# Cross-attention and feed-forward on eight cores: norm weights behind the first q, an epsilon that carries a norm's scale, an earlier split, and zero products ahead of the last turns

## The chip, the cores and the metric

One Trainium2 chip, eight cores. Each core takes one batch row (256 tokens of x, 1601 tokens of context); the weights are repeated on every core, and the cores don't talk to each other. The time is device microseconds of the slowest core.

## The reference, cut to what matters

```python
h = layernorm(x)                                   # 256 x 256 per batch row
q = rmsnorm((h @ Wq) by head, eps) * gq            # 16 heads of 128
k = rmsnorm((ctx @ Wk) by head, eps) * gk          # 1601 rows
x = x + softmax(q @ k.T / sqrt(128)) @ (ctx @ Wv) @ Wo
h = layernorm(x)
# bitlinear: rmsnorm, rows quantised to 8 bits by their largest magnitude, ternary weights
h = layernorm(gelu(silu(bitlinear(h, w1, b1)))) * ln_g + ln_b
x = x + bitlinear(h, w2, b2)
```

The RMS norm of q is mean(q²) over a head's 128 numbers plus eps = 1e-5, under a root. A factor r in front of q comes out of it as q·r / sqrt(r²·mean(q²) + eps) = q / sqrt(mean(q²) + eps / r²); for the layer norm in front, 1/r² is the row's variance plus eps.

## The kernel before, in words

Every engine has a program of its own, written out by hand; semaphores order them, and each engine works through its list in order. Products in 32-bit precision are made of three bf16 products (upper by upper, upper by lower, lower by upper parts; lines 1110 to 1114), so each operand is split: ScalarE copies the upper part, VectorE subtracts it (`lower`, line 669).

**The head.** SyncE starts the loads in the order x, Wq's first quarter, the context turned (two pieces), Wk's first quarter, and the rest behind; ScalarE's queue starts the two norm weights once x is there (lines 609 to 611). TensorE begins with 16 products of zeros (line 1319), then works off the list `BEFORE` (line 69): both halves of xln turned, q's first four heads for both tiles, five tiles of k, the first turn of q (two heads), a tile of k, the first pass of q through Wk ("wk"), two tiles of k. VectorE: `x_normed` (line 722) makes the layer norm of x with an inverse root of nine small instructions (`rsqrt`, line 697); then per entry of the list it makes lower parts, and between them, in an order written out in lines 1001 to 1019, the lower parts of cT (the turned context, in three pieces: `cT_lower`, line 671, tiles 0 to 4, 5 to 7, 8 to 12) and of Wk, the norm weights' products (`scales_and_guard`, line 684: gq times gk as a column, and a guard for the exponentials), q's inverse roots (`q_scales`, line 759) and the first multiply of q by them (`normalise_first`, line 774). ScalarE sums q's and k's squares (line 470), copies q's turn scaled by the weights' column (`turn_upper`, line 477, which waits for that column), and makes the exponentials. GpSimd splits Wq's first quarter once xln is made (line 428), then WkT's, then multiplies the second pair of heads once k's first scales are there.

**The middle.** 104 steps (eight pairs of heads times 13 context tiles): scores, exponentials, weighted sums, with the other projections planned between them (`AT`, line 71).

**The tail.** The feed-forward part in two tiles of 128 rows. `ffn_front` (line 907) centres and quantises a tile on VectorE, the two tiles' instructions alternating (`both`, line 1030); TensorE turns and multiplies it (`ffn_turn1`, `ffn_up`); then tanh and gelu on ScalarE, the norm, y and its largest magnitude (`ffn_y`, line 966), quantisation (`quantise_right` on ScalarE, the left part of tile 1 on VectorE), turns (`ffn_turn2`, line 1286), products (`ffn_down`), the last scale (`ffn_scale2`, line 983) and the output (`ffn_out`). `keep_busy` (line 1311) issues products of zeros whose result nobody reads: 8 ahead of the first turns, 8 behind the products of `ffn_up`.

## Time and profile before

| | us |
|---|---|
| median of the runs (lowest) | 274.61 (273.96) |
| the profiled execution | 274.69 |
| its span, first to last instruction of the slowest core (core 5) | 272.9 |
| spans of the other cores | 269.3 to 272.2 |
| TensorE, VectorE, ScalarE busy in the span | 238.4, 225.7, 215.1 |

A row of a timeline gives the start in us, the duration, the engine, the line, the operation, what it writes and reads with its form, and in brackets how long the engine had stood idle before it and what ended that. DVE is VectorE, ACT ScalarE, PE TensorE, PEld its weight loads, POOL GpSimd, SP SyncE. Matmuls are pipelined, so their durations overlap.

### The profile page before, as it was taken

What the parts mean: (1) busy time and instruction counts of PE and PEld (TensorE: products, weight loads), DVE (VectorE), ACT (ScalarE), POOL (GpSimd) and SP (SyncE); (2) the same over time, 40 slices, a digit from 0 to 9 for tenths busy, and PEclk for the clock granted to TensorE, in tenths of its full rate; (3) what the DMA queues carried; (4) which work ended last, traced back from release to release, by engine and by line L of the source; (5) the groups of instructions that cost most, each with busy time, mean ns of one, the idle gap of its engine ahead of it and who ended that gap; (6) DMA issues with size and microseconds to landing.
All of it is one profiled execution on the core that took longest, in us unless ns stands there. A gap on an engine that the chain in (4) does not pass through costs nothing.

```text
span 272.9 us, 4242 instructions; the slowest of 8 cores (269.3 to 272.9 us)
## 1 busy us (share of the span) xinstructions
PE 238.4 (87%) x1176; PEld 115.6 (42%) x1176; DVE 225.7 (83%) x513; ACT 215.1 (79%) x753; POOL 10.6 (4%) x21
## 2 busy tenths in 40 slices
PE   8847699999899999999899999999999999946044
PEld 2313244443455445444454445455555445412022
DVE  3547959999789767699698797899999989898984
ACT  1573799999968899899869968889799996617572
POOL 2210500000000000000000000000000000000200
PEclk9995999999999999999999999999999999997755
DMA  6899960000000000000000001920000000000001
GB/s 146 180 294 327 314 191 23 1 2 0 1 4 0 0 0 4 0 0 5 0 0 0 2 1 48 319 97 0 0 4 0 1 2 0 0 0 0 1 0 38
DMA packets 5892, 13.69 MB, mean 50 GB/s; under 512 B 429, under 2 KB 2926, under 8 KB 5358
## 3 DMA queue, kind: packets, MB, share of 16 engines
q1 hardware_dynamic: 5582, 13.31, 16.5%
q10 hardware_dynamic: 288, 0.13, 0.4%
q8 instruction: 9, 0.15, 0.2%
q14 instruction: 13, 0.11, 0.1%
HBM read 13.17 MB, written 0.26 MB: 49 GB/s over the span
## 4 chain that ended last, share of the span: by engine, by line
PE 67%; DVE 13%; ACT 10%; DMA 6%; issue 4%; DVEq 0%; ACTq 0%
PE bank L1112 19%; PE bank L1114 18%; PE bank L1113 18%; ACT squares_out L470 5%; DMA g_rows<-in_gk 4%; PE bank L1266 4%; ACT p_f L526 3%; PE bank L1192 2%; DMA x_res<-in_x 1%; DVE p_lo L669 1%; PE bank L1173 1%; DVE p_f L937 1%; PE bank L1152 1%; PE bank L1151 1%; PE bank L1155 1%
## 5 line engine op out<-in xcount | busy, mean ns | idle before, releaser
L526 ACT ACTIVATE p_f<-bank,guard,rk 128x256 f32<-128x256 f32 (+1 forms) x208 | 108.7, 598 | 18.8 <-PE bank L1114 17.7
L669 DVE TENSOR_TENSOR p_lo<-p_f 128x512 bf16<-128x512 f32 (+1 forms) x92 | 64.3, 699 | 18.1 <-ACT p_f L526 16.8
L470 ACT ACTIVATE squares_out<-bank 128x128 bf16<-128x128 f32 x224 | 60.9, 341 | 1.2 <-PE bank L1114 1.1
L845 DVE TENSOR_TENSOR acc<-acc,p_f 128x512 f32<-128x512 f32 (+1 forms) x88 | 60.0, 682 | 1.6 <-ACT p_f L526 0.7
L470 ACT ACTIVATION_READ_ACCUMULATOR squares_out<-bank 128x1 f32 x224 | 54.8, 274 | 0.0
L1114 PE MATMUL bank<-qp_hi,cT_lo 128*128 128x512 bf16 (+1 forms) x104 | 39.3, 378 | 0.0
L1113 PE MATMUL bank<-qp_lo,cT_hi 128*128 128x512 bf16 (+1 forms) x104 | 39.3, 378 | 0.0
L1112 PE MATMUL bank<-qp_hi,cT_hi 128*128 128x512 bf16 (+1 forms) x104 | 39.3, 377 | 0.0
L1112 PE MATMUL bank<-p_f,c_hi 128*128 128x512 bf16 (+1 forms) x92 | 35.7, 388 | 0.7 <-ACT o_f L442 0.5
L1114 PE MATMUL bank<-p_f,c_lo 128*128 128x512 bf16 (+1 forms) x92 | 35.6, 387 | 0.0
L1113 PE MATMUL bank<-p_lo,c_hi 128*128 128x512 bf16 (+1 forms) x92 | 34.7, 377 | 0.0
L1112 PE MATMUL bank<-wk_f,cT_hi 128*128 128x512 bf16 x52 | 20.7, 397 | 4.7 <-issue 2.5
L1114 PE MATMUL bank<-wk_f,cT_lo 128*128 128x512 bf16 x52 | 20.4, 392 | 0.0
L1113 PE MATMUL bank<-wk_lo,cT_hi 128*128 128x512 bf16 x52 | 20.0, 384 | 0.0
L1113 PEld LDWEIGHTS bank<-qp_lo,cT_hi 128*128 128x128 bf16 (+1 forms) x104 | 10.1, 97 | 15.6 <-issue 3.6
L1112 PEld LDWEIGHTS bank<-qp_hi,cT_hi 128*128 128x128 bf16 (+1 forms) x104 | 10.2, 98 | 13.8 <-issue 2.6
L1114 PEld LDWEIGHTS bank<-qp_hi,cT_lo 128*128 128x128 bf16 (+1 forms) x104 | 10.1, 97 | 12.3
L869 DVE SCALAR_TENSOR_TENSOR x_res<-bank,rec,x_res 128x256 f32<-128x256 f32 x32 | 13.9, 476 | 0.6 <-PE bank L1114 0.5
L1114 PEld LDWEIGHTS bank<-p_f,c_lo 128*128 128x128 bf16 (+1 forms) x92 | 8.8, 96 | 11.9
L1297 PE MATMUL bank<-identb,f_q 128*128 128x128 bf16 x16 | 2.0, 308 | 13.3 <-ACT f_q L596 12.2
L1112 PEld LDWEIGHTS bank<-p_f,c_hi 128*128 128x128 bf16 (+1 forms) x92 | 8.9, 97 | 9.9 <-ACT o_f L442 1.4
L1113 PEld LDWEIGHTS bank<-p_lo,c_hi 128*128 128x128 bf16 (+1 forms) x92 | 8.9, 97 | 9.0 <-issue 0.3
(190 smaller groups left out, 357.7 us busy)
## 6 DMA issues: line engine op xcount, KB each, us to landing
wq_all<-in_Wq SPq DMA_DIRECT2D x4, 512.0 KB, 13.5
wo_f<-in_Wo SPq DMA_DIRECT2D x1, 2048.0 KB, 17.0
wk_f<-in_Wk SPq DMA_DIRECT2D x4, 256.0 KB, 8.7
wvT<-in_WvT SPq DMA_DIRECT2D x1, 1024.0 KB, 11.3
wq_all<-in_w1T SPq DMA_DIRECT2D x1, 1024.0 KB, 7.2
wq_all<-in_w2T SPq DMA_DIRECT2D x1, 1024.0 KB, 10.2
ctx_f<-in_ctx SPq DMA_DIRECT2D x1, 768.0 KB
wkT_f<-in_WkT SPq DMA_DIRECT2D x1, 768.0 KB, 9.1
```

The source lines that it names most:

```text
L470: ins = act.activation(squares_out[:, n % 2, h], src[:, h], ACT.Square, accum_out=sums[:, j:j + 1])
L526: e = act.activation(p_f[0:rows, t, q], bank[0:rows, s, q], ACT.Exp, scale=rk[0:rows, g, at + j:at + j + 1], bias=guard[0:rows, 1:2])
L669: dve.tensor_tensor(dst, src, hi, ALU.subtract).then_inc(made, 1)
L845: dve.tensor_tensor(acc[0:rows, u % 2, :], a, p_f[0:rows, t, :], ALU.add).then_inc(added, 1)
L869: ins = dve.scalar_tensor_tensor(out=x_res[:, c % QT, :], in0=bank[:, bank_at(i), j * DIM:(j + 1) * DIM], scalar=rec[:, u % 2, c:c + 1], i ...
L937: dve.scalar_tensor_tensor(out=f_a[:, t, cols], in0=bank[:, UP_BANK[t][c], :], scalar=f_s1[:, t:t + 1], in1=b1_bc[:, cols], op0=ALU.mult, ...
L1112: pe.matmul(dst, a_hi, b_hi, start=start, stop=False)
L1113: pe.matmul(dst, a_hi, b_lo, start=False, stop=False)
L1114: return pe.matmul(dst, a_lo, b_hi, start=False, stop=stop)
L1151: pe.matmul(dst, xlnT_hi[:, k, rows], wq_hi[:, k, cols], start=(k == 0), stop=False)
L1192: last = pe.matmul(dst[:, a * DIM:(a + 1) * DIM], wvT[:, h * C:(h + 1) * C], wo_f[:, h, :], start=True, stop=True)
L1266: last = pe.matmul(dst, ctx_f[0:rows, t, :], p_f[0:rows, t, :], start=start, stop=stop)
```

## The change

Five edits. On VectorE, the norm weights' products and the guard (`scales_and_guard`) come behind q's first scales and the first multiply instead of ahead of them. The layer norm in front is only centred: its inverse root goes, and q's epsilon becomes a column, eps times (variance plus eps), so that `q_scales` has one instruction per tile instead of one for both. The third piece of cT is split ahead of the first qp_lo instead of behind it. In the tail, tile 1's first quantisation moves from VectorE to ScalarE (`quantise_second`), and the last scale is made between the quantisation's instructions and ahead of tile 0's output. On TensorE, 14 products of zeros, released by tile 0's y, stand ahead of that tile's turn, and 5 ahead of tile 1's.

```diff
@@ -54,7 +54,7 @@
     CT_COLS = ((0, CT_TILES * P), (CT_TILES * P, NT * P))
     CT_CUTS = (CT_TILES, 8, NT)
     BANK_O, JOB_BANKS = 4, (5, 6, 7)
-    BUSY = (8, 8)
+    BUSY = (8, 8, 14, 5)
     WARM_UP = 16
     IDLE_WORK = {("q", 0, 0): 2, ("turn", 0, 0): 3, ("scores", 0, 0): 1}
@@ -185,7 +185,7 @@
         n2q, rq, nq = sb("n2q", [P, G4, QT * 4]), sb("rq", [P, G4, QT * 4]), sb("nq", [P, QT * 4])
         n2k, rk, nk = sb("n2k", [P, G4, NT * 4]), sb("rk", [P, G4, NT * 4]), sb("nk", [P, NT * 4])
         ln_st, ln_mv = sb("ln_st", [P, QT, 6]), sb("ln_mv", [P, QT, 2])
-        ln_v, ln_r, ln_t = sb("ln_v", [P, QT]), sb("ln_r", [P, QT]), sb("ln_t", [P, QT])
+        ln_v = sb("ln_v", [P, QT])
         qf = sb("qf", [P, QT, W])
         qT_hi, qT_lo = sb("qT_hi", [P, 2, W], BF16), sb("qT_lo", [P, 2, W], BF16)
         qp_hi, qp_lo = sb("qp_hi", [P, 3, W], BF16), sb("qp_lo", [P, 3, W], BF16)
@@ -298,6 +298,7 @@
         f_q2_made, f_turned2 = by_tile("f_q2_made"), by_tile("f_turned2")
         f_q2T_made = by_tile("f_q2T_made")
         f_down_done, f_biased, f_out_made = by_tile("f_down_done"), by_tile("f_biased"), by_tile("f_out_made")
+        x_scale_made, x_scaled = sem("x_scale_made"), sem("x_scaled")
         f_mean_made, f_varied = by_tile("f_mean_made"), by_tile("f_varied")
         f_scale_made, f_scaled, f_q2b_made = by_tile("f_scale_made"), by_tile("f_scaled"), by_tile("f_q2b_made")
@@ -559,6 +560,14 @@
                     act.activation(wT[:, k * F:(k + 1) * F], w, ACT.Sign, bias=round_down[:, 0:1]).then_inc(w_ternary, 1)
                     yield
+            def quantise_second():
+                act.wait_ge(x_scale_made, 1)
+                act.activation(xln[:, 1, :], xln[:, 1, :], ACT.Identity, scale=f_f1[:, 1:2], bias=round_up[:, 0:1]).then_inc(x_scaled, 1)
+                act.wait_ge(x_scaled, 1)
+                act.activation(f_q1[:, 1, :], xln[:, 1, :], ACT.Identity, bias=round_down[:, 0:1]).then_inc(f_q1_made[1], 1)
             def q1_turned(t):
                 act.wait_ge(f_turned1[t], 1)
                 copy(f_q1T[:, t].rearrange("p k q -> p (k q)"), bank_bf16(TURN1_BANK[t])[:, 0:KC * P]).then_inc(f_q1T_made[t], 1)
@@ -631,6 +640,7 @@
                 if n < ROUND_AT or n % 2 == 0:
                     next(sums, None)
             act.activation(warm[:], guard[:, 1:2], ACT.Gelu)
+            quantise_second()
             for t in range(QT):
                 q1_turned(t)
             for c in range(FH):
@@ -728,11 +738,9 @@
                 for t in range(QT):
                     ins = dve.bn_aggr(ln_mv[:, t, :], ln_st[:, t, :])
                 yield from link(ins)
-                yield from link(dve.tensor_scalar(ln_v[:], ln_mv[:, :, 1], ROOT_ROOM, EPS * ROOT_ROOM, ALU.mult, ALU.add))
-                yield from rsqrt(ln_r[:], ln_v[:], ln_t[:])
                 for t in range(QT):
-                    dve.tensor_scalar(xln[:, t, :], x_res[:, t, :], ln_mv[:, t, 0:1], ln_r[:, t:t + 1],
-                                      ALU.subtract, ALU.mult).then_inc(xln_made, 1)
+                    dve.tensor_scalar(xln[:, t, :], x_res[:, t, :], ln_mv[:, t, 0:1], None, ALU.subtract).then_inc(xln_made, 1)
+                yield from link(dve.tensor_scalar(ln_v[:], ln_mv[:, :, 1], EPS * ROOT_ROOM, EPS * EPS * ROOT_ROOM, ALU.mult, ALU.add))
             def x_lower(i, t):
                 dve.wait_ge(xT_hi_made, t + 1)
@@ -758,8 +766,12 @@
             def q_scales(g):
                 q_summed(g)
-                yield from link(dve.tensor_scalar(n2q[:, g, :], n2q[:, g, :], ROOT_ROOM / D, EPS * ROOT_ROOM, ALU.mult, ALU.add))
+                for t in range(QT):
+                    c = slice(4 * t, 4 * t + 4)
+                    ins = dve.tensor_scalar(n2q[:, g, c], n2q[:, g, c], ROOT_ROOM / D, ln_v[:, t:t + 1], ALU.mult, ALU.add)
+                yield from link(ins)
                 yield from rsqrt(rq[:, g, :], n2q[:, g, :], nq[:])
                 dve.sem_inc(rq_made, 1)
@@ -916,10 +928,13 @@
                 yield from link(dve.tensor_reduce(f_am1[:, col], xln[:, t, :], AX.X, ALU.max, apply_absolute_value=True))
                 yield from link(dve.tensor_scalar(f_f1[:, col], f_am1[:, col], 1.0 / 127.0, QEPS * EPS / 127.0, ALU.mult, ALU.max))
                 yield from link(dve.reciprocal(f_f1[:, col], f_f1[:, col]))
-                for ins in quantise(f_q1[:, t, :], xln[:, t, :], xln[:, t, :], f_f1[:, col]):
-                    if ins is not None:
-                        ins.then_inc(f_q1_made[t], 1)
-                    yield
+                if t:
+                    dve.sem_inc(x_scale_made, 1)
+                else:
+                    for ins in quantise(f_q1[:, t, :], xln[:, t, :], xln[:, t, :], f_f1[:, col]):
+                        if ins is not None:
+                            ins.then_inc(f_q1_made[t], 1)
+                        yield
             def ffn_scale1(t):
@@ -1003,19 +1018,19 @@
                 if JOBS[i] == ("x", QT - 1, 0):
                     cT_lower(0)
                     wk_lower0()
-                    whole(scales_and_guard())
                 elif JOBS[i] == ("q", QT - 1, 0):
                     whole(q_scales(0))
                     normalise_first()
+                    whole(scales_and_guard())
                 elif JOBS[i] == ("k", 1, 0):
                     cT_lower(1)
                 elif JOBS[i] == ("turn", 0, 0):
                     early = k_scales(0, K_PART, 0)
                     for _ in range(6):
                         next(early)
+                    cT_lower(2)
                 elif JOBS[i] == ("wk", 0, 0):
                     whole(early)
-                    cT_lower(2)
                     c_upper(0, C_CUT)
             def front_and_scale(t):
@@ -1099,9 +1114,11 @@
             whole(both(ffn_root(0), ffn_mean(1)))
             whole(both(ffn_y(0), ffn_centre(1)))
             whole(both(ffn_root(1), ffn_scale2(0)))
-            whole(ffn_y(1))
+            last = ffn_y(1)
+            for _ in range(3):
+                next(last)
+            whole(both(last, ffn_scale2(1)))
             ffn_out(0)
-            whole(ffn_scale2(1))
             ffn_out(1)
@@ -1342,6 +1359,9 @@
                     ffn_up(t, c)
             keep_busy(BUSY[1], BUSY_BANK[1])
             for t in range(QT):
+                if t == 0:
+                    pe.wait_ge(f_y_made[0], 1)
+                keep_busy(BUSY[2 + t], BUSY_BANK[1])
                 ffn_turn2(t)
                 ffn_down(t)
```

## Rows read from the trace of the kernel before

**Rows 1.** The page, chain that ended last: shares of the span by engine.

```profile
PE 67%; DVE 13%; ACT 10%; DMA 6%; issue 4%; DVEq 0%; ACTq 0%
```

**Rows 2.** Timeline of core 5, head, VectorE: start us, duration us, what.

```profile
16.73 1.06 DVE L689 TENSOR_TENSOR g_rows<-g_rows 128x128 f32<-128x128 f32 x1 [4.67 <-DMA g_rows<-in_gk]
...
19.03 0.16 DVE L762 TENSOR_SCALAR n2q<-n2q 128x8 f32<-128x8 f32 x1
...
19.23 0.17 DVE L700 TENSOR_SCALAR nq<-n2q 128x8 int32<-128x8 int32 x1
...
21.84 0.68 DVE L747 TENSOR_REDUCE n2k<-sq 128x4 f32<-128x512 f32 x1
```

**Rows 3.** Timeline of core 5, head: TensorE's turn of x, ScalarE's last square of q.

```profile
8.02 0.73 PE L1163 MATMUL bank<-ident,xln 128*128 128x128 f32 x4 [0.76 <-DVE xln L734]
...
14.12 0.27 ACT L470 ACTIVATION_READ_ACCUMULATOR squares_out<-bank 128x1 f32 x1
```

**Rows 4.** Core 5, tail: a stretch (busy us by engine, PEclk the granted clock), then the timeline.

```profile
258.00:272.00 14.00, 5.78 (x32) 3.61 (x32) 10.43 (x40) 7.30 (x12) 0.00 (x0) 0.50 0.05 18
...
244.99 3.53 PE L1283 MATMUL bank<-wT,f_q1T 128*128 128x512 bf16 x8
...
248.31 1.99 PE L1314 MATMUL bank<-zeros,identb 128*128 128x512 bf16 x8
...
255.86 1.28 DVE L970 SCALAR_TENSOR_TENSOR p_f<-p_f,f_z,wk_f 128x1024 f32<-128x1024 f32 x1
...
262.50 1.04 PE L1297 MATMUL bank<-identb,f_q 128*128 128x128 bf16 x8 [12.20 <-ACT f_q L596]
...
265.07 0.20 ACT L587 ACTIVATION_READ_ACCUMULATOR p_f<-p_f 128x1 f32 x1
...
266.87 1.01 PE L1297 MATMUL bank<-identb,f_q 128*128 128x128 bf16 x8 [1.11 <-DVE f_q L905]
...
268.23 1.87 PE L1308 MATMUL bank<-wT,wk_lo 128*128 128x256 bf16 x8 [0.35 <-ACT wk_lo L442]
...
270.20 0.48 DVE L995 SCALAR_TENSOR_TENSOR xln<-bank,f_s,x_res 128x256 f32<-128x256 f32 x1 [1.07 <-PE bank L1308]
```

**Rows 5.** Timeline of core 1, head: TensorE, ScalarE and VectorE.

```profile
11.11 0.39 PE L1151 MATMUL bank<-wq_all,xlnT_hi 128*128 128x512 bf16 x1 [1.88 <-DMA wq_all<-in_Wq]
...
16.58 0.27 ACT L470 ACTIVATION_READ_ACCUMULATOR squares_out<-bank 128x1 f32 x1
...
15.72 0.29 DVE L689 TENSOR_TENSOR g_rows<-g_rows 128x128 f32<-128x128 f32 x1 [1.43 <-DMA g_rows<-in_gk]
...
20.70 0.68 DVE L747 TENSOR_REDUCE n2k<-sq 128x4 f32<-128x512 f32 x1
...
25.04 0.69 DVE L669 TENSOR_TENSOR qp_lo<-bank,qp_hi 128x512 bf16<-128x512 f32 x1 [0.41 <-ACT qp_hi L442]
```

**Rows 6.** Timeline of core 5 around cT's third piece.

```profile
26.86 0.69 DVE L669 TENSOR_TENSOR qp_lo<-bank,qp_hi 128x512 bf16<-128x512 f32 x1 [1.06 <-ACT qp_hi L442]
...
28.42 1.04 POOL L415 TENSOR_TENSOR qf<-qf,rq 128x512 f32<-128x512 f32 x1 [10.78 <-DVEq L772]
28.50 1.31 DVE L676 CAST cT_hi<-wT 128x640 bf16<-128x640 f32 x1 [0.21 <-DVE rk L708]
...
30.59 0.55 DVE L809 CAST c_hi<-ctx_f 128x768 bf16<-128x768 f32 x1
...
30.77 0.39 PE L1112 MATMUL bank<-wk_f,cT_hi 128*128 128x512 bf16 x1 [2.10 <-issue]
...
31.64 0.60 ACT L463 ACTIVATE sq<-bank 128x512 f32<-128x512 f32 x1 [1.74 <-PE bank L1114]
```

**Rows 7.** Timeline of core 5, first quantisation: VectorE and ScalarE.

```profile
243.55 0.35 DVE L904 TENSOR_SCALAR xln<-xln,f_f 128x256 f32<-128x256 f32 x1
...
244.55 0.72 ACT L442 ACTIVATE f_q1T<-bank 128x256 bf16<-128x256 bf16 x2 [5.76 <-PE bank L1276]
```

**Rows 8.** The cores: span and mean granted clock.

```profile
core 1: 271.1 us, clock 0.960
```

## The prediction

> **What bounds the kernel now.** I read the chain of waits first. TensorE carries 67% of it [rows 1], so from about 42 us to 236 us the kernel is a row of products, and only what moves the start of that row, or lies behind its end, can pay. The change touches just these: the first 40 us and the last 30 us. I therefore read the timelines of both ends, engine by engine, on the slowest core (core 5, span 272.9 us, 274.69 us with the 1.8 us around it), and then the same stretch on the other cores, because the time is that of the slowest of eight. The profiled execution stands at the median of the runs shown (274.61 us).
>
> In the head VectorE waits 4.67 us for the norm weights and only then, in its queue's order, makes q's scales, though q's squares have long been summed [rows 2, 3]. In the tail TensorE runs at a granted clock of 0.50, that is 1.2 GHz, after a long idle stretch [rows 4].
>
> **The change, part by part.**
>
> *1. Norm weights behind q.* VectorE works from 16.73 us (weights land) to 21.84 us without a gap: 2.30 us for the weights' products and guard, then 2.81 us for q's scales and the first multiply [rows 2]. All that follows on it (two sums of k, the second piece of cT, qT_lo) starts at 21.84 us. q's squares are complete at 14.39 us (14.12 plus 0.27) [rows 3]. Put first, q's part lies in the wait, and 2.81 us leave the path if the squares are ready by 16.73 - 2.87 = 13.86 us (2.81 plus one more small instruction, 0.06 us, because the epsilon is now per row). They are 0.5 us short of that; the next edit has to give it. What is late next is the weights themselves: qT_hi on ScalarE still waits for them.
>
> *2. The first norm's scale carried into q's epsilon.* It removes ten small instructions of the kind of q's scales, which come 0.20 us apart (19.03, 19.23 us and on) [rows 2]: some 2.0 us. But TensorE waited only 0.76 us for xln [rows 3]; ahead of that it was still in its warm-up products. So 0.76 us of the 2.0 can appear, none where the weights of q land late. With it the squares are ready at 13.6 us, and part 1 is worth its full 2.8 us on core 5. Bounds: 2.3 us (nothing from this edit) to 2.8 us. GpSimd waits for xln too and then splits Wq; it gains the same and no more than the load allows. The 0.06 us for q's three later groups lie in VectorE's filling work.
>
> *On another core it is otherwise.* On core 1 the first product of q waited 1.88 us for Wq and its squares were ready at 16.85 us (16.58 plus 0.27), after the norm weights at 15.72 us [rows 5]. There the old order hid the weights' products in the wait for the squares and the new one puts them behind: 16.85 + 2.87 + (2.30 less the 0.77 us by which its first multiply took 1.06 instead of 0.29 us [rows 2, 5]) = 21.25 us, against 20.70 us before [rows 5]. It loses 0.55 us; with the slow multiply it would lose 1.3 us.
>
> *3. cT's third piece sooner.* TensorE stands 2.10 us until this piece is split, and ScalarE then 1.74 us for the squares that hang on it; ScalarE is what ends last from there to 40 us, so 1.74 us is the most it gives [rows 6]. The price: a cast and a subtraction now stand ahead of qp_lo in VectorE's queue. The cast took 1.31 us beside GpSimd's multiply of q, and a larger one 0.55 us [rows 6]; by the latter the cast is 0.46 us, and the subtraction by qp_lo's 0.69 us for 512 columns 0.86 us: 1.3 us together, 2.2 us with the slow cast. GpSimd's multiply waits for k's scales, which now come behind, so I take 1.3 us. On core 5 VectorE idles 1.06 us ahead of qp_lo [rows 6] and 0.25 us are left: the gain is 1.5 us. On core 1 the idle time is 0.41 us [rows 5], and 0.9 us are left: the gain is 0.85 us. Bounds over cores: 0 to 1.74 us.
>
> The Trainium skill (GPSIMD Engine Reference, Key points) says that GpSimd shares its SBUF interfaces with VectorE and contends with VectorE's instructions that use two ports or two SBUF inputs. The slow cast fits it, and by it the moved cast is quick and the gain on core 5 is 1.5 us; were the cast slow by itself, the gain would be 0.6 us. The rule also speaks against the move: the cast of the context, which now follows k's scales directly, meets GpSimd's multiply in its place, at some 0.8 us, and would take that much back wherever the first p_lo and not ScalarE's squares ended last.
>
> *4. The second tile's first quantisation on ScalarE.* VectorE loses two instructions; the first, 0.35 us, stands between the first tile's two [rows 7], so the first tile's comes about 0.2 us sooner. ScalarE was idle for 5.76 us [rows 7] and does two passes of 256 columns, at 0.36 us each by its copies of that size, some 0.8 us with a wait: it is done just when the first tile's turn ends. Worth -0.2 us; bounds -0.3 to +0.4 us, the latter if ScalarE is late for its copies.
>
> *5. Zero products ahead of the last turns.* Fourteen products start when y of tile 0 is made (255.86 + 1.28 = 257.14 us) and the turn they stand ahead of starts at 262.50 us [rows 4]: 5.36 us of cover. At the low clock a 512-column product takes 0.44 us (3.53 for 8), near full clock 0.25 us (1.99 for 8) [rows 4]: all fourteen take 3.5 to 6.2 us. After its earlier idle stretch TensorE ran slow from 244.99 us to about 248.3 us and then fast [rows 4], and the transposes just ahead of them are short. I take eight to ten slow and the rest fast, 5.0 to 5.4 us, 5.2 us as the value: just inside the cover. From there on turns and products run at full clock. The path from the last turn to the last output, 266.87 to 270.20 us [rows 4], holds half the turns (about 0.5 us), a ScalarE copy that keeps its time, and 1.87 us of products; the clock saves 0.25 and 0.9 us, 1.15 us together. The five products behind the first tile take 1.2 us and end before the second turn.
>
> *6. The last scales interleaved.* VectorE's ten instructions of the last scale come ahead of the first tile's output; three lie beside the quantisation. Seven at 0.2 to 0.25 us and an output of 0.48 us end at about 269.0 us, just ahead of the shortened products, so nothing is lost to them. The first now stands ahead of the release of ScalarE's half: 0.1 us. It also adds a wait for tile 1's squares of y, complete at 265.27 us [rows 4], 0.1 us before they are needed; behind that wait stands the quantisation itself, for which TensorE's last turn waits. Parts 4 to 6: 0.2 + 1.15 - 0.1 = 1.3 us.
>
> **The sum.** Core 5: 272.9 - 2.8 - 1.5 - 1.3 = 267.3 us. Core 1: 271.1 [rows 8] + 0.55 - 0.85 - 1.3 = 269.5 us. Which core's Wq is late is a matter of the execution; I take the middle, 268.4 us, and with 1.8 us around it **270.2 us**, 1.6% less. The case's own range is 269.0 to 271.6 us.
>
> **The rivals.**
>
> *a. No core is late.* If in the runs after all cores behave as core 5, and part 3 gives its full 1.74 us, the span is 267.1 us and the time 268.9 us. For it: core 1's load stood out. Against: it needs all eight cores in time, in each execution.
>
> *b. The clock stays low in the tail.* All fourteen products slow: 6.2 us, to 263.3 us. The first turn is 0.8 us late; with its products it takes 3.2 us at that clock, as the second tile's do (266.87 to 270.10 us) [rows 4], to 266.5 us; five more slow products end at 268.7 us, 1.9 us after the last turn started before, and the new wait of part 6 is late with it. The tail costs 1.7 (1.9 less part 4's 0.2) instead of giving 1.3 us: 273.2 us. For it: the cover is only 0.15 us longer than my own value, and the granted clock was 0.50 for the whole of the stretch 258 to 272 us, with the second tile's products in it [rows 4]. Against: the earlier return of the clock. The Trainium skill (TensorE: Matmul & The Clock Gate, What's actually happening) says the point at which the clock changes is not tied to the kernel and varies from run to run; by it this rival would hold on some cores and not on others, and the slowest would decide. No row here shows this tail with products in it.
>
> *c. q's weights land later still (slower).* Place: the first product of q. With the new order q's scales and the weights' products are one chain behind Wq's landing, so the span of a core like core 1 is 269.5 us at a landing of 11.1 us [rows 5] and grows one for one. From a landing of 14.5 us it passes 272.9 us; at 16 us the time is 276.2 us. For it: core 1 was already at 11.1 us, and the old order has there a slack that the new one lacks. Against: nothing in the change delays loads.
>
> *d. The head's gain is taken back.* If something between 42 us and 236 us waits for a fixed time, only the tail is left: 273.4 us. Against: TensorE carries the chain there without a wait for a load.
>
> **How the numbers follow.** Forecast 0.55, a 0.22, b 0.13, c 0.05, d 0.05. A measurement of this kernel can tell about 2% from no change, 5.5 us, so 269.1 us is the border: rival a and a small part of the forecast lie below it. Faster by over 2%: 0.26; within 2%: 0.72; slower by over 2%: 0.02, the far end of c. The range goes from 268.2 us (a, with 0.7 us more, as ScalarE's copies of the turns may start as much sooner as the turns) to 272.8 us (b with a tail that costs 1.3 us, some cores being spared).
>
> **What would show it.** Right: q's scales on VectorE ahead of the weights' products, and the first turn of q at 16 to 20 us instead of 22 us; TensorE without its 2.1 us wait at the third piece; on most cores qp_lo 2 to 3 us sooner; a granted clock of 1.00 in the last 8 us with products at half their duration; the last turn no later against the last y than now. Wrong: cores on which q's squares end after the norm weights have landed and that now end last by more than 2 us; zero products still running when the first turn could start; VectorE idle at the wait for y's squares; a longer stretch between the first steady product and the end of the attention.

## The result, and the profile after

The changed kernel takes 272.74 us (median of 19 executions) against 275.08 us: a ratio of 0.9924, with a 95% interval of 0.9902 to 0.9946. It is faster, by 2.3 us or 0.8%, where 4.4 us or 1.6% had been forecast. Ratios and means here and below leave out the executions in which half of the chip or all of it ran at a low clock.

Since the cores' spans differ from execution to execution, two means are given throughout: the mean span of all eight cores, and the mean of the slowest core's span. For the kernel before they are 271.55 and 273.60 us (33 executions, beside the first four experiments), for the changed one 268.34 and 270.79 us (19 executions). The mean core has won 3.2 us, the slowest 2.8 us.

The chain that ended last, on the slowest core of the profiled execution (core 0, span 270.6 us), by engine and by line:

```profile
PE 68%; DVE 11%; ACT 10%; DMA 5%; issue 3%; SPq 1%; DVEq 0%; ACTq 0%
PE bank L1131 19%; PE bank L1129 19%; PE bank L1130 19%; DMA wk_f<-in_Wk 5%; ACT squares_out L471 5%; PE bank L1283 4%; ACT p_f L527 3%; PE bank L1209 2%; PE bank L1169 1%; PE bank L1172 1%; DVE p_f L985 1%; PE bank L1168 1%; DVE f_am L987 1%; DVE qT_lo L825 1%; PE bank L1190 1%
```

In the kernel before the load of the norm weights stood in it with 4%. It has gone, and another load, the first quarter of Wk, stands at the head of the chain with 5%. The spans of the eight cores:

```profile
core 0: 270.6 us, clock 0.975
core 1: 267.6 us, clock 0.974
core 2: 270.4 us, clock 0.962
core 3: 266.8 us, clock 0.974
core 4: 269.3 us, clock 0.974
core 5: 269.6 us, clock 0.965
core 6: 269.3 us, clock 0.956
core 7: 269.6 us, clock 0.967
```

Two cores are where the forecast put a core with early loads (267.3 us); the slowest are 3 to 4 us behind them. The head on such an early core, core 3, on GpSimd, TensorE and VectorE:

```profile
7.19 1.89 POOL L401 TENSOR_TENSOR wq_lo<-wq_all 128x1024 bf16<-128x1024 f32 x1 [4.62 <-DMA wq_all<-in_Wq]
...
8.32 0.40 PE L1168 MATMUL bank<-wq_all,xlnT_hi 128*128 128x512 bf16 x1 [1.34 <-DVE xlnT_lo L679]
...
13.06 0.36 DVE L773 TENSOR_SCALAR n2q<-n2q,ln_v 128x4 f32<-128x4 f32 x2 [0.87 <-ACT squares_out L471]
...
16.07 1.13 DVE L699 TENSOR_TENSOR g_rows<-g_rows 128x128 f32<-128x128 f32 x1
...
18.45 0.68 DVE L755 TENSOR_REDUCE n2k<-sq 128x4 f32<-128x512 f32 x1
...
19.42 0.56 DVE L679 TENSOR_TENSOR cT_lo<-wT,cT_hi 128x384 bf16<-128x384 f32 x1
...
20.08 0.39 PE L1129 MATMUL bank<-wk_f,cT_hi 128*128 128x512 bf16 x1 [3.17 <-issue]
...
20.50 0.74 DVE L825 SCALAR_TENSOR_TENSOR qT_lo<-bank,g_col,qT_hi 128x512 bf16<-128x512 f32 x1
```

The order is the new one, and VectorE has hardly a gap from q's scales to qT_lo. To the first sum of k (18.45 us) it works 5.4 us; in the kernel before it worked 5.1 us, from the weights at 16.73 us to that sum at 21.84 us [rows 2]. So the edit does not shorten the row of work, it lets it begin when q's squares are ready instead of when the weights have landed. On core 2 they are ready much later (TensorE, GpSimd, and VectorE's start):

```profile
10.31 0.39 PE L1168 MATMUL bank<-wq_all,xlnT_hi 128*128 128x512 bf16 x1 [2.62 <-DMA wq_all<-in_Wq]
...
10.32 1.89 POOL L401 TENSOR_TENSOR wq_lo<-wq_all 128x1024 bf16<-128x1024 f32 x1 [7.75 <-DMA wq_all<-in_Wq]
...
12.27 1.04 PE L1172 MATMUL bank<-wq_lo,xlnT_hi 128*128 128x512 bf16 x2 [0.89 <-POOL wq_lo L401]
...
13.09 0.63 PE L1168 MATMUL bank<-wq_all,xlnT_hi 128*128 128x512 bf16 x1
...
17.46 0.36 DVE L773 TENSOR_SCALAR n2q<-n2q,ln_v 128x4 f32<-128x4 f32 x2 [3.97 <-ACT squares_out L471]
```

And the stretch 12 to 15 us of that core (engines' busy time in us, then the granted clock, the DMA share and GB/s):

```profile
12.00:15.00 3.00, 2.73 (x7) 1.02 (x8) 1.49 (x2) 1.63 (x9) 0.21 (x1) 0.52 0.95 266
```

GpSimd's split starts when Wq lands, so Wq lands 3.1 us later here than on core 3 (10.32 against 7.19 us). q's first product starts 2.0 us later, since on core 3 it does not wait for Wq but for VectorE's lower part of x, and q's scales start 4.4 us later. Two things come on top of the later first product: GpSimd's split of Wq hangs on the same load, so TensorE waits for it too (0.89 us), and after these waits the granted clock is 0.52, nearly 1.2 GHz throughout, and each product of q's second half takes 0.63 instead of 0.39 us. From q's first product to the end of its last 2.8 us pass on core 3; cores 0, 4 and 7, which wait for the split at the full clock, take 3.9 us, and cores 2, 5 and 6 at the low clock 5.1 to 5.5 us.

On core 0 it is the first quarter of Wk that is late; the third piece of cT and what follows stand in the same timeline:

```profile
16.63 0.69 DVE L679 TENSOR_TENSOR wk_lo<-wk_f 128x512 bf16<-128x512 f32 x1 [4.04 <-DMA wk_f<-in_Wk]
...
27.48 0.49 DVE L686 CAST cT_hi<-wT 128x640 bf16<-128x640 f32 x1
...
28.00 0.83 DVE L679 TENSOR_TENSOR cT_lo<-wT,cT_hi 128x640 bf16<-128x640 f32 x1
...
28.74 0.68 DVE L679 TENSOR_TENSOR qp_lo<-bank,qp_hi 128x512 bf16<-128x512 f32 x1
...
30.29 1.04 POOL L416 TENSOR_TENSOR qf<-qf,rq 128x512 f32<-128x512 f32 x1 [10.27 <-DVEq L784]
...
30.71 1.04 DVE L821 CAST c_hi<-ctx_f 128x768 bf16<-128x768 f32 x1 [0.55 <-DVE rk L718]
```

The split of Wk stands ahead of q's scales in VectorE's queue, so a late Wk holds them too. k's products, for which TensorE stands 3.56 us here, then take 0.63 us each as well. The moved cast takes 0.49 us where it took 1.31 [rows 6].

The tail on core 0, ScalarE and TensorE:

```profile
242.57 0.60 ACT L567 ACTIVATE xln<-xln,round_up,f_f 128x256 f32<-128x256 f32 x1 [4.49 <-DVEq L932]
...
243.20 0.51 ACT L569 ACTIVATE f_q<-xln,round_down 128x256 bf16<-128x256 f32 x1
...
256.06 4.56 PE L1331 MATMUL bank<-zeros,identb 128*128 128x512 bf16 x14 [8.41 <-DVEq L986]
261.31 0.62 PE L1314 MATMUL bank<-identb,f_q 128*128 128x128 bf16 x8 [0.68 <-ACT f_q L605]
262.48 1.03 PE L1325 MATMUL bank<-wT,wk_lo 128*128 128x256 bf16 x8 [0.55 <-ACT wk_lo L443]
...
265.67 0.61 PE L1314 MATMUL bank<-identb,f_q 128*128 128x128 bf16 x8 [1.08 <-DVE f_q L917]
```

The fourteen zero products end 0.7 us before the turn can start, the turn takes 0.62 and the products 1.03 us, where they took 1.01 to 1.04 and 1.87 us at the low clock [rows 4].

Stage by stage, as the mean over the eight cores of one profile each (us): q's scales start at 17.71 before and 15.51 after; qT_lo at 22.58 and 22.82; the first exponential at 27.55 and 28.32; from there to the last split of the row sums 207.09 and 205.08; from that to the end 36.56 and 35.74. The head has given nothing, though q's scales start 2.2 us sooner. They have changed places with the weights' products in VectorE's row of work, and the row as a whole starts hardly sooner. Before, it started with the weights' products, at 15.81 us in the mean (14.78 to 16.73 us, the last on core 5, on which the prediction read its 2.8 us); after, it starts with q's scales, at 15.51 us (13.06 to 17.46 us). On the late cores it starts later than it did on any core of the profile before. TensorE shows the same: q's first turn starts 1.2 us sooner (19.43 against 20.65 us), but the next tile of k then stands 2.4 to 3.2 us on seven of the eight cores (0.4 to 0.85 us before) until the second piece of cT is split, on core 3 at 19.98 us. That split comes at the end of the row, and its cast starts at 21.2 us in the mean of the cores, as before (21.1 us). (Landings differ between executions: e1_tail below has the head of the kernel before, and its first exponential comes at 28.41 us in its profile. Hence the means over many executions in the tables.)

### The profile page after: what moved, and what is told of

It is laid out like the page before. It is cut to its first block, busy times and chain, and to the rows that moved or that the text cites. A ratio compares the mean times of both kernels' runs of the same rounds, so it can differ in the third digit from the quotient of the medians.

```text
span 270.6 us, 4254 instructions; the slowest of 8 cores (266.8 to 270.6 us)
## 1 busy us (share of the span) xinstructions
PE 239.1 (88%) x1172; PEld 116.0 (43%) x1195; DVE 223.7 (83%) x506; ACT 216.2 (80%) x755; POOL 10.6 (4%) x21
## 4 chain that ended last, share of the span: by engine, by line
PE 68%; DVE 11%; ACT 10%; DMA 5%; issue 3%; SPq 1%; DVEq 0%; ACTq 0%
PE bank L1131 19%; PE bank L1129 19%; PE bank L1130 19%; DMA wk_f<-in_Wk 5%; ACT squares_out L471 5%; PE bank L1283 4%; ACT p_f L527 3%; PE bank L1209 2%; PE bank L1169 1%; PE bank L1172 1%; DVE p_f L985 1%; PE bank L1168 1%; DVE f_am L987 1%; DVE qT_lo L825 1%; PE bank L1190 1%
## 5 line engine op out<-in xcount | busy, mean ns | idle before, releaser
L679 DVE TENSOR_TENSOR p_lo<-p_f 128x512 bf16<-128x512 f32 (+1 forms) x92 | 64.6, 703 | 16.2 <-ACT p_f L527 14.7
L471 ACT ACTIVATION_READ_ACCUMULATOR squares_out<-bank 128x1 f32 x224 | 54.1, 268 | 0.0
L1130 PE MATMUL bank<-qp_lo,cT_hi 128*128 128x512 bf16 (+1 forms) x100 | 37.8, 378 | 0.4
L1129 PE MATMUL bank<-qp_hi,cT_hi 128*128 128x512 bf16 (+1 forms) x97 | 36.6, 378 | 0.7 <-DVE qp_lo L679 0.6
L1129 PE MATMUL bank<-p_f,c_hi 128*128 128x512 bf16 (+1 forms) x88 | 34.1, 388 | 0.6 <-ACT o_f L443 0.5
L1130 PE MATMUL bank<-wk_lo,cT_hi 128*128 128x512 bf16 x52 | 20.8, 400 | 0.6 <-ACT squares_out L471 0.6
L1331 PE MATMUL bank<-zeros,identb 128*128 128x512 bf16 x33 | 9.3, 429 | 8.5 <-DVEq L986 8.4
```

The source lines that it names most:

```text
L471: ins = act.activation(squares_out[:, n % 2, h], src[:, h], ACT.Square, accum_out=sums[:, j:j + 1])
L679: dve.tensor_tensor(dst, src, hi, ALU.subtract).then_inc(made, 1)
L1129: pe.matmul(dst, a_hi, b_hi, start=start, stop=False)
L1130: pe.matmul(dst, a_hi, b_lo, start=False, stop=False)
L1331: pe.matmul(bank[:, b, :], identb[:], zeros[:], start=True, stop=True)
```

## The experiments

All on eight cores, with the kernel before timed beside them. In the tables, "mean" and "slowest" are the differences of the mean core and of the slowest core to the kernel before in the same set (us). A difference of slowest cores is uncertain by some 0.2 to 0.6 us (their spans scatter by 0.4 to 1.3 us, over 5 to 12 executions of each changed program). The runs e and f were on one chip, h on another, g and i on a third; across these only the differences to the kernel before can be compared safely.

**The parts one at a time, in the kernel before.** The edits are taken from the diff of the change: all of it from the zero products, ScalarE's quantisation and the interleaved last scale (parts 4 to 6) in e1_tail, the new layer norm and `q_scales` (part 2) in e3_epsilon, and

```diff
 e2, behind ("x", 1, 0) and ("q", 1, 0):
-                    whole(scales_and_guard())
                     normalise_first()
+                    whole(scales_and_guard())
 e4, behind ("turn", 0, 0) and ("wk", 0, 0):
                         next(early)
+                    cT_lower(2)
                     whole(early)
-                    cT_lower(2)
```

Expected of e1_tail:

> The kernel before with the parts of the tail alone (tile 1's first quantisation on ScalarE, the zero products ahead of the last turns, the interleaved last scale). Theory T1 (each edit does on its core what was predicted; the head of the slowest core is now set by late loads): the tail is untouched by loads, so it gives its whole 1.3 to 1.6 us on every core, 273.5 to 273.8 against 275.1. Rival R-tail (the shortfall lies in the tail): at most 0.5 us, 274.6 or more. The prediction's own term: -1.3 us.

Expected of e2_weights:

> The kernel before with part 1 alone: the norm weights' seven instructions behind the first normalised q. The prediction's terms: -2.8 us on a core whose Wq is there, +0.55 us on a core whose Wq is late, in the middle -1.1 us: 274.0. T1: the median core falls by 1 us or more, but the slowest core waits for its loads in either order, so the time moves by 0 to -0.6 us: 274.5 to 275.1. Rival R-order (the new order itself costs on every core): slower, 275.5 or more, and the median core no faster.

Expected of e3_epsilon:

> The kernel before with part 2 alone: the first norm's root of ten instructions gone, its scale in q's epsilon. The prediction: at most -0.76 us of the 2.0 us, nothing where Wq is late, since TensorE's warm-up products and Wq stand in front. T1: 0 to -0.3 us, 274.8 to 275.1. Rival (the head is bound by VectorE's chain on every core, the slowest too): -1.5 to -2 us, 273.1 to 273.6.

Expected of e4_third:

> The kernel before with part 3 alone: cT's third piece cast and split right behind the sixth instruction of the first k scales, ahead of the first qp_lo. The prediction: -0.85 us (the core with late Wq) to -1.5 us (the core with early Wq). T1: nearly the same, -0.6 to -1.2 us, 273.9 to 274.5, as the third piece's wait comes behind the loads on every core; on cores where the first quarter of Wk is late it shrinks. Rival R-third (the wait only changes places: qp_lo's delay eats it): -0.3 us or less.

| | ratio (95%) | median us | mean | slowest |
|---|---|---|---|---|
| e1_tail | 0.9976 (0.9943 to 1.0009) | 274.63 | -1.03 | -1.27 |
| e2_weights | 0.9979 (0.9953 to 1.0005) | 274.87 | -0.70 | -0.65 |
| e3_epsilon | 1.0004 (0.9977 to 1.0031) | 275.56 | +0.43 | +0.02 |
| e4_third | 0.9929 (0.9900 to 0.9958) | 273.25 | -1.52 | -1.97 |

The third piece alone gives almost the whole gain in time, more than T1 and the prediction had for it. It lies where it was looked for, between the first exponential and the last split of the row sums. Core 1 of the kernel before, and core 1 of e4_third:

```profile
26.76 1.04 ACT L526 ACTIVATE p_f<-bank,guard,rk 128x256 f32<-128x256 f32 x2
...
234.22 0.69 DVE L669 TENSOR_TENSOR acc_lo<-acc 128x512 bf16<-128x512 f32 x1
```

```profile
27.70 1.02 ACT L526 ACTIVATE p_f<-bank,guard,rk 128x256 f32<-128x256 f32 x2 [0.61 <-PE bank L1114]
...
232.81 0.69 DVE L669 TENSOR_TENSOR acc_lo<-acc 128x512 bf16<-128x512 f32 x1
```

207.5 us have become 205.1, and 205.1 or 205.2 us on all eight cores (206.4 to 207.6 before). The tail gives its 1.3 us on the slowest core's span; of the time it gives 0.7 us by the ratio, less than T1 had, and 1.1 us by the mean of its executions. The ratio's interval holds T1's value and R-tail's. The weights alone give 0.6 us of the time, as T1 had it, and 0.7 us on the mean core, where T1 had 1 us or more and the prediction's middle 1.1 us. The epsilon gives nothing: the first product of q starts at 9.88 us in the mean of the cores, against 9.81. R-order is out (no slower), R-third too. On the mean core the four add up to 2.8 us, near the whole's 3.2 us; on the slowest core to 3.9 us, where the whole gives 2.8 us.

Where the root's 2 us went can be followed in e3_epsilon: x's layer norm is ready 2.15 us sooner in the mean of the cores (4.83 against 6.98 us), x's turns start 0.76 us sooner (6.83 against 7.59 us), as forecast, but ScalarE's copy of them only 0.4 us sooner (8.03 against 8.41 us). On six of the eight cores ScalarE has issued the norm weights' loads and loaded a table just before. After that q's first product waits for Wq on four cores, and on the other four for VectorE's lower part, which hangs on that copy. Core 4:

```profile
7.56 1.28 ACT L442 ACT_TABLE_LOAD   x1 [7.56 <-issue]
...
8.85 0.66 ACT L442 ACTIVATE xlnT_hi<-bank 128x256 bf16<-128x256 f32 x2
...
10.16 0.40 PE L1152 MATMUL bank<-wq_all,xlnT_hi 128*128 128x512 bf16 x1 [2.04 <-DVE xlnT_lo L669]
```

**Loads.** f1_rows_wk takes the loads of the norm weights off ScalarE's queue; f2_rows_act issues them later there; f3_swap and f4_swap_before exchange two loads in the changed kernel and in the kernel before:

```diff
 f1:  load_wk(0)
+     for k, row in enumerate((gq, gk)):
+         sp.dma_start(g_rows[:, k, :], row.partition_broadcast(P)).then_inc(ld["g"], 16)
 f2:  cT_upper(0)
+     act.dma_start(g_rows[:, 0, :], gq.partition_broadcast(P)).then_inc(ld["g"], 16)
+     act.dma_start(g_rows[:, 1, :], gk.partition_broadcast(P)).then_inc(ld["g"], 16)
 f1, f2, at the start of ScalarE's program:
-     act.dma_start(g_rows[:, 0, :], gq.partition_broadcast(P)).then_inc(ld["g"], 16)
-     act.dma_start(g_rows[:, 1, :], gk.partition_broadcast(P)).then_inc(ld["g"], 16)
 f3, f4:
-     load_wk(0)
      sp.dma_start(cT_f[:, b:SK], ctxT[:, b:]).then_inc(ld_cT[1], 16)
+     load_wk(0)
```

Expected of f1_rows_wk:

> The changed kernel with the loads of the two norm-weight rows taken off ScalarE's queue, where their 256 small packets run beside the first loads, and put on SyncE's queue right behind the first quarter of Wk. Theory T2 (the head now begins when q's squares are ready, and these hang on the landings of Wq and of cT's first piece; the head of the slowest core carries the spread of these landings into its span): Wq, cT and Wk land up to 2 us sooner (the rows' packets take 0.8% of 16 engines' span, 2.2 us) and q's scales start 0.5 to 1.5 us sooner in the mean of the cores, below 15.5 us; time 271.3 to 272.3 us against 272.7 for the changed kernel (0.986 to 0.990 of the kernel before). Rival R-other (the landings are not what q's squares wait for, or the rows take nothing from the other loads): 272.5 or more; or the weights are now late themselves and wait on VectorE behind the first multiply.

Expected of f2_rows_act:

> The changed kernel with the two loads of the norm-weight rows issued by ScalarE behind its copy of cT's first piece instead of ahead of its first copy. T2: Wq and cT land sooner as with the rows behind Wk, but the rows are issued at 9 to 11 us and ScalarE's issue of 2 to 2.7 us stands ahead of q's squares, so the gain is taken back: 272.3 to 274 us. R-other: as the changed kernel, 272.7, plus the issue, 274 to 275.

Expected of f3_swap:

> The changed kernel with cT's rest (480 KB) loaded ahead of the first quarter of Wk, so that this quarter lands 2 to 4 us later. T2 and rival c of the prediction: VectorE splits Wk ahead of q's scales, so q's scales start later one for one from where Wk lands behind q's squares; time 2 to 3.5 us more than the changed kernel, 274.7 to 276.2. R-hidden (the head has slack behind Wk's landing): at most 0.7 us more, 273.4 or less.

Expected of f4_swap_before:

> The kernel before with the same swap. T2: there VectorE waits for the norm weights behind the split of Wk, so a late Wk is partly hidden in that wait (mean start of the weights 15.8 us, of the split 12.0 us): at most half of what it costs the changed kernel, 275.2 to 276.7. R-hidden: 275 to 275.7, the same small cost in both; if Wk's late products are what ends last in both kernels, the cost is the same 2 to 3.5 us: 277.4 to 278.9.

| | ratio (95%) | median us | mean | slowest |
|---|---|---|---|---|
| f1_rows_wk | 0.9886 (0.9852 to 0.9920) | 272.62 | -3.80 | -2.70 |
| f2_rows_act | 0.9989 (0.9960 to 1.0017) | 274.63 | -1.92 | -0.77 |
| f3_swap | 0.9914 (0.9885 to 0.9943) | 272.73 | -2.90 | -2.59 |
| f4_swap_before | 1.0023 (0.9997 to 1.0049) | 275.98 | +0.13 | +0.81 |

f3_swap speaks against T2's first form: the split of Wk came 1.3 to 2.5 us later than in the two profiles of the changed kernel (14.3 us in the mean of the cores, against 13.0 and 11.8), q's scales moved by 0.3 and 0.6 us (15.76 against 15.51 and 15.12), and the time stayed. Wk is late for q's scales only on single cores, as on core 0 above; as a rule it is Wq. In the kernel before the same swap (f4) costs 0.8 us on the slowest core and nothing on the mean core: 275.98 us lies in T2's range, but the ratio's interval reaches no change. f1 leaves q's scales where they were (15.31 us); its ratio lies in T2's range, its median in R-other's: it settles nothing. In f2 q's scales do start 1.0 us sooner in the mean, but now the weights come late, as it said; on its slowest core VectorE waits 7.00 us for them:

```profile
24.63 0.29 DVE L698 TENSOR_TENSOR g_rows<-g_rows 128x128 f32<-128x128 f32 x1 [7.00 <-DMA g_rows<-in_gk]
```

**What a late Wq costs.** From q's first product to the end of its last, the cores of the profile after with q's first product at 9.70 and 10.01 us took 3.9 us, core 2 took 5.5 us, at the low clock. So a third theory, T3, is put to the test: in g1_idle10 ten zero products instead of two stand ahead of q's products. g2_root_back undoes part 2 in the changed kernel, g4_weights_first part 1; g3_hold makes SyncE wait for Wq before it issues the later loads:

```diff
 g1:
-    IDLE_WORK = {("q", 0, 0): 2, ("turn", 0, 0): 3, ("scores", 0, 0): 1}
+    IDLE_WORK = {("q", 0, 0): 10, ("turn", 0, 0): 3, ("scores", 0, 0): 1}
 g3:  load_wq(0)
+     sp.wait_ge(ld_wq[0], 16)
```

Expected of g1_idle10:

> The changed kernel with ten zero products instead of two ahead of q's first products, some 1.8 us more of work for TensorE while it waits for Wq. Theory T3 (with the root gone TensorE is through its x turns 1 us sooner and stands longer for Wq; then the granted clock falls for q's products, and a late Wq costs twice): on cores whose Wq lands at 10 to 11 us q's last product ends 3.9 us behind the first instead of 5.4, fewer such cores show a low clock there; cores with Wq at 8.3 us lose up to 1 us but don't decide. Time 0.6 to 1.5 us less than the changed kernel, 271.2 to 272.1. Rival R-delay (the added products only delay): the mean core 0.5 us later and the time 272.7 to 273.5.

Expected of g2_root_back:

> The changed kernel without part 2: the first norm's root of ten instructions back on VectorE, q's epsilon as before. The prediction: slower by 0 to 0.76 us, 272.7 to 273.5. T3: no slower and rather faster, by 0 to 0.8 us, 271.9 to 272.7, since TensorE stands a shorter time for Wq and q's scales start with one instruction less; the first product of q stays where it is, at 9.3 to 9.9 us in the mean of the cores.

Expected of g3_hold:

> The changed kernel with SyncE holding back cT, Wk and all later loads until the first quarter of Wq has landed. If the loads share the engines (R-share), Wq lands 1 us or more sooner on every core, 8.3 us or less in the mean, and the spread between cores shrinks; if they are served in the order of issue (R-order), Wq lands where it did, 9.3 to 9.6 us, and cT's first piece, behind which q's squares stand on ScalarE, comes 2 us later: time 1 to 2.5 us more, 273.7 to 275.2. Either way q's squares should follow the later of the two landings.

Expected of g4_weights_first:

> The changed kernel with part 1 undone: the norm weights' seven instructions ahead of q's scales again. The prediction: +1.1 us in the middle (+2.8 us on a core whose Wq is early, -0.55 us on one whose Wq is late): 273.8. T2: the mean core +0.7 us or more, but the slowest core, whose squares come behind the weights in either order, +0 to +0.7 us: 272.7 to 273.4.

| | ratio (95%) | median us | mean | slowest |
|---|---|---|---|---|
| g1_idle10 | 0.9874 (0.9846 to 0.9902) | 271.45 | -3.34 | -3.67 |
| g2_root_back | 0.9905 (0.9875 to 0.9935) | 272.77 | -3.06 | -2.78 |
| g3_hold | 0.9906 (0.9883 to 0.9928) | 272.45 | -2.50 | -2.94 |
| g4_weights_first | 0.9915 (0.9887 to 0.9943) | 272.08 | -2.77 | -2.82 |

With part 1 or part 2 taken out again the slowest core is where it was (-2.81 with both), and the mean core loses 0.2 and 0.4 us (-3.21 with both); g4's time is even below what either theory had. g1 does what T3 says. g3_hold shows what the landings hang on: GpSimd's split of Wq, which starts when Wq is there, begins at 6.7 us in the mean of the cores instead of 8.9, cT's first piece comes later (its copy at 11.7 instead of 10.2 us), and q's squares, which stand behind that copy in ScalarE's queue, end as late as before. So the loads share the engines (R-share), and what one wins the other loses. Core 0 of g3_hold:

```profile
7.23 1.89 POOL L402 TENSOR_TENSOR wq_lo<-wq_all 128x1024 bf16<-128x1024 f32 x1 [4.66 <-DMA wq_all<-in_Wq]
...
12.62 0.74 ACT L444 ACTIVATE cT_hi<-wT 128x640 bf16<-128x640 f32 x1 [5.30 <-DMA wT<-in_ctxT]
...
16.42 0.36 DVE L774 TENSOR_SCALAR n2q<-n2q,ln_v 128x4 f32<-128x4 f32 x2
```

**Dose and controls for the zero products.** h2_idle16 has sixteen of them, h3_before_idle10 ten in the kernel before, h4_without_1_2 is the changed kernel with ten but without parts 1 and 2, h1_rows_behind has ten and the weights' loads behind cT's rest on SyncE's queue. i1_changed and i2_idle10_again are the changed kernel and g1's, side by side.

Expected of h1_rows_behind:

> The changed kernel with ten zero products ahead of q, and the loads of the norm-weight rows on SyncE's queue behind cT's rest. If the landings set what is left: Wq and cT land 0.5 us sooner or more, q's scales start at 14.5 to 15 us in the mean of the cores against 15.4, time 270.5 to 271.2. If the weights become the late ones (VectorE waits for them behind the first multiply, as with the issue on ScalarE): the mean start of the weights' product behind 19 us, time 271.5 to 273.

Expected of h2_idle16:

> The changed kernel with sixteen zero products ahead of q instead of ten. T3 (the low clock is what the products take away): with ten none of the eight cores showed slow products of q, so nothing is left to gain; the six more take 1.3 us and now stand ahead of q where Wq lands before 11 us: the mean core 0.6 to 1.1 us later than with ten, the time 271.2 to 272.3. If more of them still help, something else than the clock is at work: below 271.0.

Expected of h3_before_idle10:

> The kernel before with the same eight more zero products ahead of q. T3: there TensorE ends its x turns 1 us later and stands less for Wq, few cores show a low clock, and the weights hide part of a late q: 0 to -0.6 us, 274.4 to 275.1; later on cores with an early Wq. If the zero products help for a reason that has nothing to do with the change: -1.3 us as in the changed kernel, 273.8.

Expected of h4_without_1_2:

> The changed kernel with ten zero products, but parts 1 and 2 undone (norm weights ahead of q's scales, root of ten instructions back). If the two edits pay on the slowest core once the clock is held: 0.5 to 1.2 us more than with them, 271.9 to 272.6. If they pay nothing there even so, because the slowest core's squares come behind the weights in either order: 271.2 to 271.7.

Expected of i1_changed:

> The changed kernel as it is, beside the one with ten zero products ahead of q on the same chip. Its ratio to the kernel before should be 0.990 to 0.995, the mean span of its cores 268.3, that of its slowest core 270.8 us; two or three of eight cores with q's products at the low clock.

Expected of i2_idle10_again:

> The changed kernel with ten zero products ahead of q. If the low clock behind a late Wq costs the slowest core what the profiles show (1.5 us on the cores that have it): the slowest core 0.8 to 1.3 us below the changed kernel beside it, the mean core the same within 0.3 us, the standard deviation over the cores 0.9 us against 1.4. If the first comparison was chance: both times within 0.5 us.

| | ratio (95%) | median us | mean | slowest | scatter of cores |
|---|---|---|---|---|---|
| h1_rows_behind | 0.9910 (0.9874 to 0.9945) | 271.85 | -2.79 | -2.75 | 1.07 |
| h2_idle16 | 0.9906 (0.9870 to 0.9941) | 271.96 | -2.29 | -2.85 | 0.73 |
| h3_before_idle10 | 1.0043 (1.0011 to 1.0075) | 275.71 | +0.38 | +1.01 | 1.52 |
| h4_without_1_2 | 0.9898 (0.9864 to 0.9931) | 272.17 | -2.82 | -2.73 | 1.22 |
| i1_changed | 0.9903 (0.9870 to 0.9936) | 272.84 | -2.90 | -2.79 | 1.43 |
| i2_idle10_again | 0.9860 (0.9829 to 0.9892) | 271.73 | -3.26 | -3.95 | 0.80 |

The slowest core of i1_changed (core 0) and the core with the latest Wq of g1_idle10 (core 4), on TensorE:

```profile
11.65 0.39 PE L1168 MATMUL bank<-wq_all,xlnT_hi 128*128 128x512 bf16 x1 [3.42 <-DMA wq_all<-in_Wq]
...
13.61 1.03 PE L1172 MATMUL bank<-wq_lo,xlnT_hi 128*128 128x512 bf16 x2 [0.89 <-POOL wq_lo L401]
14.44 0.63 PE L1168 MATMUL bank<-wq_all,xlnT_hi 128*128 128x512 bf16 x1
...
16.15 0.83 PE L1172 MATMUL bank<-wq_lo,xlnT_hi 128*128 128x512 bf16 x2
```

```profile
10.95 0.39 PE L1168 MATMUL bank<-wq_all,xlnT_hi 128*128 128x512 bf16 x1 [0.79 <-DMA wq_all<-in_Wq]
...
12.91 0.60 PE L1172 MATMUL bank<-wq_lo,xlnT_hi 128*128 128x512 bf16 x2 [0.89 <-POOL wq_lo L401]
13.35 0.39 PE L1168 MATMUL bank<-wq_all,xlnT_hi 128*128 128x512 bf16 x1
...
14.26 0.59 PE L1172 MATMUL bank<-wq_lo,xlnT_hi 128*128 128x512 bf16 x2
```

From the first product to the end of the last 5.3 us pass in the one and 3.9 us in the other, the wait for GpSimd's split being the same; from 12 to 15 us the granted clock is 0.70 in the one and 1.00 in the other. Of the 48 cores in the six profiles with ten or sixteen zero products one shows slow products of q; with two it is 26 of 112. Part 2 is not what makes the clock fall: 16 of 64 cores with it, 10 of 48 without it, and that half of T3 falls. In time the ten products take 1.1 us off the changed kernel (271.73 against 272.84 us side by side, 271.45 in the set before), and 1.2 us off the slowest core's span (269.77 against 270.93 us), while the mean core gains 0.4 us: the scatter over the cores falls from 1.43 to 0.80 us. That is the best version found here. Sixteen products move the mean core 0.6 to 1.0 us back (by its span, and by the difference to the kernel before) and help no further. In the kernel before ten cost 1.0 us on the slowest core, against T3; its slowest core waits for the weights until 18.6 us, which products can't hasten, but what makes the loss isn't shown. h4 leaves it open whether parts 1 and 2 pay once the clock is held. Its time lies in the range expected if they do (271.9 to 272.6 us), and its slowest core gains 2.73 us on the kernel before, where g1 and i2 gain 3.67 and 3.95 us; but these are other sets on another chip, and the slowest spans themselves differ by no more than the uncertainty (270.17 against 269.6 and 269.8 us). h1 shows no gain from moving the weights' packets.

## Why the prediction was wrong

**The step that failed** is in the sum: "Which core's Wq is late is a matter of the execution; I take the middle, 268.4 us." As the span of the mean core that figure came out, 268.34 us over the 152 spans of 19 executions, though by luck in part: part 3 gave more than its term, parts 1 and 2 less. But the time is that of the slowest of eight, and in every execution some core is a late one; the slowest core stands 2.45 us above the mean core (2.05 us in the kernel before). With 270.8 us and the 2.06 us measured around it the sum would have been 272.9 us. The mistake was to set the middle of an early and a late core against 272.9 us, the slowest core of the kernel before, instead of against its 272.0 us, the middle of the same two cores. The sum's own late core, 269.5 us, would still have been 1.3 us short of the slowest: the price of being late was set too low as well.

**Part 1 and part 2.** The mechanism was right on the early cores: early squares, an early start. The price of being late was not. "It loses 0.55 us" was read on a core that waits for GpSimd's split at the full clock (its squares were ready 5.7 us behind q's first product, 16.85 against 11.11 us). It leaves out that TensorE, having waited, can run q's products at the low clock: on core 2 of the profile after q's scales start 7.15 us behind q's first product, on core 4, at the full clock, 5.8 us, on core 3, without the wait for the split, 4.7 us. With the clock held by ten zero products the slowest core comes to 269.6 and 269.8 us, near the 269.5 us that the sum had for a late core; part of that is luck, as part 3 gives more than its 0.85 us there. So the 1.1 us that the two parts had in the middle shows as 0.65 us alone and not at all on the slowest core of the whole (g2, g4). Part 2's 0.76 us does not appear: x's turns gain it, ScalarE's copy of them half of it, and q's first product, which hangs on Wq on four cores of e3_epsilon and on that copy on the other four, nothing. The sign "on most cores qp_lo 2 to 3 us sooner" failed too: it starts at 25.89 us in the mean of the cores, against 25.42 us before.

**Part 3** was undersized: 1.5 and 0.85 us forecast, 1.5 us measured on the mean core and 2.0 on the slowest. Its price was right (0.49 and 0.83 us for the two instructions, and qp_lo 0.2 us later behind qT_lo); the gain behind it was 2.0 us in the mean of the cores, late ones included, above the 1.74 us that the prediction named as the most. TensorE's wait ahead of the third piece's products, 1.2 to 2.3 us on the eight cores before, is gone from all eight, as forecast. The Trainium skill (GPSIMD Engine Reference, Key points) says that GpSimd contends for SBUF interfaces with VectorE's instructions that use two ports or two SBUF inputs. The trace agrees at both places: 0.49 us away from GpSimd's multiply against 1.31 beside it [rows 6], and the context's cast 1.04 us beside it against 0.55. The latter cost nothing that the stage shows.

**Parts 4 to 6** came as forecast: 1.3 us on the slowest core in e1_tail, the last turns at 0.6 us for eight, the full clock, ScalarE's two passes done at 243.71 us, 0.2 us behind the first tile's turn, and no wait at the squares of y. The time got 0.7 us of it by the ratio and 1.1 us by the mean of the executions; what lies between the slowest span and the time was 2.0 us there and 1.8 in the kernel before, for a reason that nothing here shows.

**The rivals.** a needs eight early cores, and no execution had them (lowest time 271.64 us). d is out: the middle is shorter by 2.0 us, not longer. c describes what happens on late cores: among cores at one clock q's scales do move one for one with q's first product, but the low clock comes as a step of 1.4 us on top, and other loads beside Wq can be the late one. b did not come, though its sign did: on cores 2 and 6 the zero products hold the first of the last turns back by 0.4 to 0.6 us, and yet the tails of these cores are among the shortest (35.23 and 35.31 us). Core 2:

```profile
255.88 5.85 PE L1331 MATMUL bank<-zeros,identb 128*128 128x512 bf16 x14 [6.78 <-DVEq L986]
...
259.92 1.15 ACT L605 ACTIVATE f_q<-p_f,round_down 128x1024 bf16<-128x1024 f32 x1
...
261.56 0.61 PE L1314 MATMUL bank<-identb,f_q 128*128 128x128 bf16 x8
```

The longest tails are those of cores 5 and 7, 36.5 and 36.6 us, against 35.2 to 35.8 us on the others. 0.4 to 0.5 us of that lies ahead of the fourteen zero products, where the first products of the feed-forward part still run at the low clock (core 5, 242 to 246 us, granted clock 0.50); cores 1, 3 and 4 lose as much there against cores 0, 2 and 6. The other 0.8 to 1.0 us lies behind the last output instruction: 3.0 and 3.2 us pass from there to the end, 2.2 us on core 0. In the last turns the clock is full (core 0, 264 to 272 us):

```profile
242.00:246.00 4.00, 4.00 (x10) 1.32 (x9) 2.95 (x6) 2.30 (x6) 0.00 (x0) 0.50 0.00 0
```

```profile
264.00:272.00 8.00, 2.23 (x19) 1.21 (x17) 3.76 (x16) 2.41 (x4) 0.00 (x0) 1.00 0.11 35
```

In the head of the profile after core 6 lost its clock after waits of 1.47 and 0.90 us, and core 0 kept it for q's products after waits of 1.82 and 0.89 us. This agrees with the sentence of the Trainium skill (TensorE: Matmul & The Clock Gate, What's actually happening) that the point of the change varies.

## What to carry to other kernels

Where the time is that of the slowest of several cores, a gain has to be worked out for the core that will be slowest after the change, not for the one that is slowest now, and never for the middle. An order that puts work behind a load makes the time follow that load's scatter; ask what else hangs on the same landing, and what clock the engine will have after the wait. A few products of zeros in that wait took 1.1 us off the time here, where parts 1 and 2 together took nothing off the slowest core.

## What the hardware showed

The same 512 KB of Wq, on eight cores that run the same program, landed anywhere from 6.84 us (core 3) to 11.66 us (core 0) in the second profile of the changed kernel, by the start of GpSimd's split, and over 19 executions seven of the eight cores were the slowest at least once. Holding later loads back brings Wq 2.2 us sooner and the next load 1.5 us later. Of the two rows of norm weights, each 512 bytes written to all 128 partitions, the one issued at 8.0 us took 7.4 us to land and the one issued at 8.4 us 16.2 us (f2, core 3).
